# Order of TensorE's and VectorE's work and the batching of the GRU in the second layer of a graph network

### Which function is being tuned?

```python
def _gru_cell(x, hstate, Wih, Whh, bih, bhh):
    gi = x @ Wih.T + bih
    gh = hstate @ Whh.T + bhh
    ir, iz, inn = jnp.split(gi, 3, axis=1)
    hr, hz, hn = jnp.split(gh, 3, axis=1)
    r = jax.nn.sigmoid(ir + hr)
    z = jax.nn.sigmoid(iz + hz)
    n = jnp.tanh(inn + r * hn)
    return (1.0 - z) * n + z * hstate

def _gat_head(h, node_adj, edge_adj, W, a):
    hW = h @ W
    hp = (node_adj > 0).astype(hW.dtype) @ hW
    hm = (node_adj < 0).astype(hW.dtype) @ hW
    e_plus = jax.nn.leaky_relu(jnp.concatenate([hp, hm], axis=1) @ a, ALPHA)[:, 0]
    e_minus = jax.nn.leaky_relu(jnp.concatenate([hm, hp], axis=1) @ a, ALPHA)[:, 0]
    att = jnp.where(edge_adj > 0, e_plus[None, :], NEG_INF)
    att = jnp.where(edge_adj < 0, e_minus[None, :], att)
    att = jax.nn.softmax(att, axis=1)
    return att * edge_adj @ hW

# first layer: weights = where(adj < 1, exp(-2 (1/adj - 1)^2), 0)
x = _layernorm(x + weights @ (x @ W + B))
# second layer, on h = x; node_adj = edge_adj = adj without its diagonal
node_support = node_adj_norm @ h
edge_output = _gru_cell(node_support, h, edge_Wih, ...)
edge_support = sum of _gat_head over HEADS = 3, / HEADS
node_output = _gru_cell(edge_support, h, node_Wih, ...)
x = _layernorm(x + de[:, None] * edge_output + dn[:, None] * node_output)
```

### What was edited?

TensorE's step now makes the weighted sums of tile t - 3 ahead of the edge products of tile t - 1. In VectorE's step the one-hot rows and the edge logits of the next tile come between the three first softmax operations, and the first two GRU pieces come behind the third. The first eight tiles go in batches of 2, 3 and 3, so there are ten batches, and each begins three steps after the number of tiles up to its end: at steps 5, 8, 11, 15, 19, 23, 27, 31, 33 and 35, where before the nine began at 7, 11, 15, 19, 23, 27, 31, 35 and 39. The turned rows of the last four batches go to `psL` and `psM`. Where two batches meet in one step, the older one's pieces come first.

```diff
@@ -1438,8 +1438,8 @@
     SIDE = WINDOWS // 2
     BATCH = 4
     WIDE = BATCH * P
-    batches = [(4 * k, 4) for k in range(7)] + [(28, 2), (30, 2)]
-    begin = [4 * k + 7 for k in range(9)]
+    batches = [(0, 2), (2, 3), (5, 3)] + [(4 * k, 4) for k in range(2, 7)] + [(28, 2), (30, 2)]
+    begin = [a + n + 3 for a, n in batches]
     LAST = begin[-1] + 12
     batch_of = {a + i: k for k, (a, n) in enumerate(batches) for i in range(n)}
 
@@ -1488,6 +1488,8 @@
     psW = ps("psW", [P, 2, WIDE], F32, ctx)
     psI, psH = psW[:, 0, :], psW[:, 1, :]
     pbias = psN[:, 0:8]
+    LATE = len(batches) - 4
+    rows_at = [psN] * LATE + [psL, psM] * 2
     rows_l = [bank[:, 0:SUB * GROUPS * HEADS].rearrange("p (s q k) -> p s q k", q=GROUPS, k=HEADS)
               for bank in (psR, psZ)]
 
@@ -1730,7 +1732,7 @@
             if part == 0:
                 dve.wait_ge(s_tr, k + 1)
                 dve.wait_ge(s_back[k % 2], 16 * (k // 2 + 1))
-                last = dve.scalar_tensor_tensor(h, psN[:, i * P:(i + 1) * P], m["rec_all"][:, a + i, RECS - 1:RECS], h,
+                last = dve.scalar_tensor_tensor(h, rows_at[k][:, i * P:(i + 1) * P], m["rec_all"][:, a + i, RECS - 1:RECS], h,
                                                 ALU.mult, ALU.add)
                 ch.mark(last)
             elif part == 1:
@@ -1760,7 +1762,7 @@
 
         def gru(t):
 
-            for k, o in stages(t, 12, 2, 3, 4, 5, 6, 7):
+            for k, o in stages(t, 12, 5, 4, 3, 2, 7, 6):
                 if o == 12:
                     shifts(k)
                 elif o == 2:
@@ -1801,15 +1803,16 @@
             work = gru(t)
             if now:
                 softmax(t, 0)
-            next(work, None)
+            if after:
+                one_hot(t + 1)
             if now:
                 softmax(t, 1)
-            next(work, None)
+            if after:
+                edge_logits(t + 1)
             if now:
                 softmax(t, 2)
-            if after:
-                one_hot(t + 1)
-                edge_logits(t + 1)
+            next(work, None)
+            next(work, None)
             if second:
                 coefficients(t - 1, 0)
             if now:
@@ -1975,7 +1978,7 @@
                 node_sum(t - 1)
             if t < NT - 1:
                 distances(t + 1)
-            for k, o in stages(t, 13, 0, 1, 2, 3, 4):
+            for k, o in stages(t, 13, 4, 3, 2, 1, 0):
                 if o == 13:
                     normalise(k)
                 elif o == 0:
@@ -2049,7 +2052,9 @@
             pe.wait_ge(s_supc, batches[k][0] + batches[k][1])
             if k == 0:
                 pe.wait_ge(s_b8, 1)
-            if k >= 2:
+            if k:
+                pe.wait_ge(s_nsc, k)
+            if 2 <= k < LATE + 2:
                 pe.wait_ge(s_var, k - 1)
             for i in range(HEADS):
                 last = pe.matmul(psN[:, 0:n], w["gatW"][:, i, :], supT[:, k % 3, i + 1, 0:n],
@@ -2080,22 +2085,22 @@
 
         def turn_rows(k):
             pe.wait_ge(s_o, k + 1)
-            if k + 1 < len(batches):
+            if k < LATE:
                 pe.wait_ge(s_nsc, k + 2)
-            else:
-                pe.wait_ge(s_var, k)
+            elif k >= LATE + 2:
+                pe.wait_ge(s_var, k - 1)
             for i in range(batches[k][1]):
-                last = pe.transpose(psN[:, i * P:(i + 1) * P], oT[:, i * P:(i + 1) * P], m["ident"][:, :])
+                last = pe.transpose(rows_at[k][:, i * P:(i + 1) * P], oT[:, i * P:(i + 1) * P], m["ident"][:, :])
             last.then_inc(s_tr, 1)
 
         def step(t):
             if t < NT:
                 row_logits(t)
+            if 3 <= t < NT + 3:
+                weighted_sums(t - 3)
             if 1 <= t <= NT:
                 to_edges(t - 1)
-            if 3 <= t < NT + 3:
-                weighted_sums(t - 3)
-            for k, o in stages(t, 6, 0, 1, 2, 3):
+            for k, o in stages(t, 6, 3, 2, 1, 0):
                 if o == 6:
                     turn_rows(k)
                 elif o == 0:
```

### What did one profiled run look like?

One profiled execution on the slowest core, in us unless ns is written; L12 is line 12 of the kernel. 1 busy time (PEld: TensorE's weight loads), 2 busy tenths in 40 slices (PEclk: granted clock), 3 DMA queues, 4 the chain that ended last, 5 costly groups with the idle time before them and its releaser, 6 DMA issues. The chain is left out here.

```text
span 775.1 us, 13463 instructions
## 1 busy us (share of the span) xinstructions
PE 535.3 (69%) x3703; PEld 414.2 (53%) x3703; DVE 644.1 (83%) x1712; ACT 506.1 (65%) x1116; POOL 492.2 (64%) x698
## 2 busy tenths in 40 slices
PE   4656474757666657576666773277998998998982
PEld 4555474646555546465556533154665655555661
DVE  2899999999999999999999804476788888888765
ACT  1677888788878888888888410145656565656634
POOL 2047877777787778777877702777777777770010
PEclk9857867677677777776767795578999999999997
DMA  8865656566665656565655301323323323320001
GB/s 299 164 231 159 236 179 219 179 219 188 210 201 198 209 189 219 183 212 186 219 178 169 82 11 18 67 53 67 66 47 66 64 50 73 76 46 21 21 14 41
DMA packets 52518, 103.23 MB, mean 133 GB/s; under 512 B 16083, under 2 KB 43238, under 8 KB 48358
## 3 DMA queue, kind: packets, MB, share of 16 engines
q1 hardware_dynamic: 42214, 81.12, 31.5%
q0 software_dynamic: 10240, 21.32, 13.6%
HBM read 96.05 MB, written 6.36 MB: 132 GB/s over the span
## 5 line engine op out<-in xcount | busy, mean ns | idle before, releaser
L513 POOL DMA_INDIRECT G<-messages,idx x160 | 161.5, 1009 | 90.5 <-DVE idx L653 55.4
L1568 POOL DMA_INDIRECT maskT<-node_table,idx_all x160 | 164.7, 1030 | 74.3 <-issue 46.9
L875 PE MATMUL psT<-identb,sg 128*128 128x128 bf16 x1024 | 95.5, 249 | 86.9 <-ACT sg L734 84.5
L592 DVE FIND_INDEX8 pos<-pay,A 128x8 uint32<-128x1024 f32 x128 | 155.2, 1213 | 0.0
L741 ACT ACTIVATE maskT<-psT 128x1024 bf16 (+1 forms) x128 | 130.5, 1019 | 37.7 <-PE psT L875 36.2
L734 ACT ACTIVATE sg<-A 128x1024 bf16<-128x1024 f32 x128 | 134.8, 1053 | 6.6 <-issue 4.5
L875 PEld LDWEIGHTS psT<-identb,sg 128*128 128x128 bf16 x1024 | 74.6, 113 | 108.2 <-ACT sg L734 98.8
L492 POOL TENSOR_SCALAR S<-iota,rec_all,wt 128x64 f32<-128x64 f32 x180 | 101.8, 575 | 0.0
L2022 PE MATMUL psS<-maskT 128*128 128x256 f32 x384 | 95.6, 401 | 0.0
L2022 PEld LDWEIGHTS psS<-maskT 128*128 128x128 f32 x384 | 73.9, 199 | 10.5 <-issue 1.0
L908 PE MATMUL psY<-G,S 128*64 128x129 f32 x384 | 64.4, 426 | 0.0
(11 more groups left out here) (214 smaller groups left out, 1237.4 us busy)
## 6 DMA issues: line engine op xcount, KB each, us to landing
A<-in_adj SPq DMA_DIRECT2D x32, 2048.0 KB
G<-messages,idx POOLq DMA_INDIRECT x160
maskT<-node_table,idx_all POOLq DMA_INDIRECT x160, 2.8
messages<-maskT SPq DMA_DIRECT2D x8, 258.0 KB, 7.2
mt<-messages SPq DMA_DIRECT2D x32, 64.5 KB, 9.2
maskT<-in_x SPq DMA_DIRECT2D x8, 256.0 KB, 5.2
node_table<-hrow SPq DMA_DIRECT2D x32, 64.0 KB, 7.6
A<-node_table SPq DMA_DIRECT2D x7, 256.0 KB, 2.9
```

The lines of the kernel that those rows point to most:

```text
L513: pool.indirect_dma_start(G[:, b, c, :], None, msg_d[:, :], bass.IndirectOffsetOnAxis(ap=idx[:, b, c:c + 1], axis=0))\
L592: find = lambda g: dve.max_index(pos[:, 8 * g:8 * g + 8], best(g), seg(g))
L875: last = pe.transpose(psT[:, g % 2, j * P:(j + 1) * P], sg[:, g % 2, j * P:(j + 1) * P], m["identb"][:, :])
L1568: pool.indirect_dma_start(G[:, t % GB, c, :], None, padded_d[:, :], bass.IndirectOffsetOnAxis(ap=e["idx"][:, t, c:c + 1], axis=0))\
```

### How long did it take before?

| what | value |
|---|---|
| time, median of 3 runs | 774.92 us (771.24 to 774.99) |
| time of the profiled execution | 776.82 us |
| its span in the trace | 775.1 us |
| mean granted clock of TensorE | 0.807 |
| TensorE matmul busy | 535.3 us (69%) |
| VectorE busy | 644.1 us (83%) |
| ScalarE busy | 506.1 us (65%) |
| GpSimd busy | 492.2 us (64%) |

### Faster or slower?

Run time went down by 0.76%.

| | before | changed |
|---|---|---|
| time, median of 9 runs each | 774.46 us (771.24 to 777.74) | 768.92 us (766.0 to 771.45) |
| ratio, 95% interval | | 0.9924 (0.9903 to 0.9945) |
| span of the profiled execution | 775.1 us | 768.5 us |
| mean granted clock of TensorE | 0.807 | 0.800 |

The change makes the kernel 0.76% faster, 5.5 us by the medians. That is clear of noise, and about a third of the 16 us that was forecast.

What follows compares the result with a forecast made beforehand. TensorE was taken as the second layer's fullest engine, VectorE and GpSimd close behind, with the gathers capping the gain. The terms 10 + 3 + 4 - 1 = 16 us gave 759 us, range 750 to 769 us.

Steps and rivals of the forecast that it cites:

- the sums first: Second layer, TensorE's step: weighted sums ahead of edge products cover waits for the last softmax piece, 10 us net.
- the earlier start of the GRU: Second layer, early steps: starting the GRU at step 5 with two tiles fills TensorE's idle time, 3 us.
- the tail: Kernel's end: the last two batches overlap and waits ahead of the turned rows shrink, 4 us.
- one more batch: GRU batches: an added batch costs fixed parts of some small operations, 1 us.
- VectorE as the limit: Second layer's steps: late edge products and GRU pieces delay TensorE's gates, 783 us; slower by over 0.5% had chance 0.09.
- The cap: Second layer's gathers: unless they get faster, the steps can end at most some 16 to 18 us earlier.

### Why was the prediction right in direction and wrong in size?

The forecast was 759 us: 10 us from the sums first, 3 us from the earlier start of the GRU, 4 us in the tail, less 1 us for one more batch. The kernel went from 774.46 to 768.92 us. That is just inside the stated range of 750 to 769 us, by luck: the orders gave more than was forecast, and the batching, for which the terms 3, 4 and -1 stand, cost where it was to gain.

**What the change did, in one line.** Its new orders on VectorE, ScalarE and TensorE, with the old batches, make the kernel 17.6 us faster (757.09 us against 774.65 us, 0.9772 of before); its new batching takes most of that back, and 5.5 us are left.

**The steady stretch: size right, cause wrong.** The prediction gave the sums' place ahead of the edge products 10 us, since it takes away TensorE's wait for VectorE's last softmax piece. From the row logits of tile 16 to those of tile 31 the changed kernel takes 103.45 us instead of 114.82, so 11.4 us came. That this fits the 10 us is luck, for the sums first, alone, gave nothing: 776.56 us, 1.000 of before. The wait of 10.6 us in that stretch vanished, and in its place came 6.6 us of waits for edge logits and matmuls that took 4 us longer in all, at a lower granted clock (0.97 instead of 1.00). What set the pace was VectorE, which stood 9.5 us in the stretch in waits, 7.0 of them directly for gates and new states that ScalarE had not yet made, at the head of its step and ahead of the softmax. With the GRU pieces behind the softmax on VectorE, and nothing else, the stretch takes 105.95 us and the waits on ScalarE are gone. With ScalarE's order alone (the older batch's new state ahead of the younger one's gates, a line of the diff that the prediction never mentioned) it takes 110.69 us: 3.8 us of VectorE's waits are gone, and 4.1 us of the stretch. Only on top of VectorE's and ScalarE's orders do the sums first bring something, 2.0 us in this stretch and 4.3 us in all. The prediction read the row that TensorE waited in, and not the rows of what VectorE had waited for before that. The Trainium skill, page Perfetto Trace Analysis, section Optimization Strategies, says to optimise the engines that block the critical path when the matmul engine stands idle; these runs agree, since the new order on VectorE gave 8.9 us and rearranging TensorE's work around its own wait gave none.

**VectorE as the limit.** The strongest way to the other side was that late edge products hold VectorE up, and that the time then is 783 us. It did not come: with all three orders VectorE is busy for 98.6 of 104.0 us in the stretch, and the trace shows no wait of it there. TensorE is the limit there: its matmuls are busy for 103.9 of the 104.0 us, and no kernel went below 103.3 us.

**The first batches: the step that failed.** The prediction had two tiles of GRU work fill idle time from step 5 on, for a gain of 3 us, and one more batch cost 1 us. In fact the first half, from tile 0 to tile 16, got 6.2 us longer. With batches of 2, 3 and 3 the support of one batch begins in the very step in which VectorE still reads the turned rows of the batch two before it out of the same PSUM bank. TensorE waited 1.7 us for it in the step of tile 11 and 5.2 us in that of tile 15, and behind the second wait its clock was down, so that six matmuls took 4.76 us where they take 2.83; the three costs make 8.8 us. The prediction took the batch's cost from its extra operations and did not count the steps between the last reader of that bank and its next writer. With the old first batches and the rest of the change the half takes 109.10 us, 9.0 us less, and the kernel 764.19 us (0.9829 of before). With the small batches kept, and every batch from the third on begun one step later, the waits are gone as well and the half takes 105.41 us, with 519 matmuls in it where the old first batches have 498 in 109.10 us: the early start does fill idle time. But the whole is then 766.49 us, 0.9894 of before, no better than the change by the intervals, as 8.1 us are lost again in the later stretches. Of these, 5.9 us are busy time of TensorE, as the later begin moves work behind tile 16, and some 2.3 us idle time, in which VectorE waits 2.0 us for gathered rows.

**The tail: the other step that failed.** The prediction counted 4 us, for overlap of the last two batches and for waits ahead of the turned rows. The tail from tile 31 to the end takes 61.06 us, against 60.72 before. Two things cancel. The new orders take 4.0 us off the tail (56.72 us with all three and the old batches), 3.0 of them by ScalarE's order alone. The closer last batches, with the banks they turn their rows in, put 4.7 us back on: with the old last batches and the rest of the change the tail takes 56.32 us, and in the kernels with the old first batches the same comparison gives 61.37 against 56.72. They bring TensorE's last product no nearer (42.3 us behind tile 31's row logits either way), since TensorE is nearly full there (39.2 us of matmuls in them), but in the fixed orders of VectorE and ScalarE they put the row work of the two older batches ahead of the last batch's final pieces: 18.8 us from TensorE's last gate product to the end, against 14.1. These are cuts of one trace of each kernel; by the times alone the tail's part is at the edge of the noise.

**The cap.** The prediction said that the gathers let the last row logits move by at most some 16 to 18 us. No run contradicts it: with all three orders the last gather starts at 693.27 us, about where it started before (694.03 us), and the last row logits start at 698.58 us instead of 714.38, 15.8 us earlier. Of that, 2.25 us are only tile 0's earlier start. That the gathers hold the steps there is not shown, as TensorE is full up to then.

**The sum.** From tile 0's row logits to the end, in the traces: three orders, -17.6 us (287.48 to 269.93). Undoing the new first batches in the change gives 7.6 us and undoing the closer last ones 5.5 us; together 13.1, where the change is in fact 12.7 us longer than the three orders alone. The parts nearly add up. By the ratios of the times they are some 7.4 and 2.9 us of 11.8, with intervals of 1.6 to 3.4 us on each ratio, so the second part is the less certain.

### What carries over to other kernels?

When a full engine waits for another, look first at what that other engine had waited for ahead of it in its own order; moving work around the visible wait may only move the wait. Pieces of a slower pipeline belong behind the work that another engine needs next, at the place in the step where their inputs are sure to be there. And when batches or stages move closer together, count for each shared buffer the steps between its last reader and its next writer, and look at whose work then stands ahead of the last batch at the end.

### What did the runs show of the hardware?

The 5.2 us in which TensorE stood still in the changed kernel cost it speed afterwards. Its weight loads of the support's products, 0.85 us apart behind the wait, and 0.43 us apart in a later batch (timeline of the weight loads, columns start, duration, instruction, idle time before):

```profile
599.43 0.34 PEld L2060 LDWEIGHTS psN<-maskT,A 128*128 128x128 f32 x1 [0.52 <-issue]
600.28 0.34 PEld L2060 LDWEIGHTS psN<-maskT,A 128*128 128x128 f32 x1 [0.52 <-issue]
...
683.43 0.19 PEld L2060 LDWEIGHTS psN<-maskT,A 128*128 128x128 f32 x1 [0.24 <-issue]
683.86 0.19 PEld L2060 LDWEIGHTS psN<-maskT,A 128*128 128x128 f32 x1 [0.24 <-issue]
```

The mean granted clock is 0.89 from 575 to 600 us and 0.97 from 600 to 625 us, and 1.00 behind that, so TensorE ran at the lower of its two levels, 1.2 instead of 2.4 GHz, for a part of them. In the kernel before with only the sums moved ahead, waits of 2.77 and of 1.65 us for the edge logits were followed by the same: the weighted sums behind them took 4.54 us instead of 2.84. Behind one of 2.21 us they took 2.86. The Trainium skill, page TensorE: Matmul & The Clock Gate, section Part 1: The HAM clock gate, has these two levels and says that the lower one is the default, which activity releases; the trace agrees, with the factor of two between 0.85 and 0.43 us. So a wait of TensorE can cost more than its length: 1.9 us on top of 5.2 here.
